# Quotients kept in PSUM, and the feed-forward's layer norm moved into cross-attention

## What was changed

Cross-attention's quotients are made in place in the PSUM bank that holds values and sums, and read from there; the buffers `attn` and `own_tile` go. The layer norm of the feed-forward is computed in cross-attention from xout, one batch late, as pieces "ns" (statistics), "nr" (root and refinement) and "nn" (normalise and peak) in units 2 and 3, on two new positions p6 and p7; the result goes to DRAM as xn, and the running peak stays in SBUF. The block `normalise_and_first_weights` is gone; the gate block starts five steps earlier (n from -5) and prepares all twelve gate weight tiles itself.

```diff
-        PIECES = [[("kt", 3), ("kt", 4), ("kt", 5), ("sv", 1), ("kv", 0), None],
-                  [("qt", 6), ("wo", 0), ("km", 0), ("kv", 1), None, None],
-                  [("qt", 7), ("wo", 1), ("km", 1), ("kv", 2), None, None],
-                  [("km", 2), ("kv", 3), ("qt", 0), ("kv", 4), ("km", 3), None],
-                  [("kv", 5), ("km", 4), ("km", 5), ("kr", 0), ("qt", 1), ("kr", 1)],
-                  [("ks", 0), ("ks", 1), ("wo", 2), ("ks", 2), ("qt", 2), None],
-                  [("kt", 0), ("kt", 1), ("kt", 2), ("sv", 0), ("qt", 3), None],
-                  [("qt", 4), ("wo", 3), None, ("qt", 5), None, None]]
+        PIECES = [[("kt", 3), ("kt", 4), ("kt", 5), ("sv", 1), ("kv", 0), None, None, None],
+                  [("qt", 6), ("wo", 0), ("km", 0), ("kv", 1), None, None, None, None],
+                  [("qt", 7), ("wo", 1), ("km", 1), ("kv", 2), None, None, None, ("ns", 0)],
+                  [("km", 2), ("kv", 3), ("qt", 0), ("kv", 4), ("km", 3), None, ("nr", 0), ("nn", 0)],
+                  [("kv", 5), ("km", 4), ("km", 5), ("kr", 0), ("qt", 1), ("kr", 1), None, None],
+                  [("ks", 0), ("ks", 1), ("wo", 2), ("ks", 2), ("qt", 2), None, None, None],
+                  [("kt", 0), ("kt", 1), ("kt", 2), ("sv", 0), ("qt", 3), None, None, None],
+                  [("qt", 4), ("wo", 3), None, ("qt", 5), None, None, None, None]]
...
-        ORDER = ("m0 a5 s0 l0 p0 s1 m1 w3 w4 w5 a1 p1 m2 s2 p2 s3 a2 z0 m3 n0 s4 a3 p3 s5 a4 x "
+        ORDER = ("m0 a5 s0 l0 p0 p6 s1 m1 w3 w4 w5 a1 p1 p7 m2 s2 p2 s3 a2 z0 m3 n0 s4 a3 p3 s5 a4 x "
                  "p4 w0 w1 w2 p5").split()
-        DVE_ORDER = "m0 l0 m1 p0 m2 p1 m3 p2 x n0 p3 p4 p5".split()
+        DVE_ORDER = "m0 l0 m1 p0 p6 m2 p1 m3 p2 p7 x n0 p3 p4 p5".split()
...
+            def store_normal(b):
+                sp.wait_ge(n_done, at(b, 1, 1))
+                sp.dma_start(xn_v[b], normal[:, :, :]).then_inc(n_out, 16)
...
             def slot(b, u, front, back):
                 if u == 3 and back:
                     store(b - 1)
+                if u == 4 and back:
+                    store_normal(b - 1)
...
-                    wait(pe, attn_done, at(b, U, u - 1))
+                    wait(pe, attn_low, at(b, U, u - 1))
...
-                act.activation(attnt[0][:, u, :], attn[:, :], ACT.Copy).then_inc(attn_high, 1)
+                act.activation(attnt[0][:, u, :], pv_bank[u % 2][:, 0:SEQ], ACT.Copy).then_inc(attn_high, 1)
...
+            def normal_root(b, _):
+                act.wait_ge(n_var_done, at(b, 1, 1))
+                own.done(act.activation(n_root[:, :], n_var[:, :], ACT.Ln))
+                act.activation(n_root[:, :], n_root[:, :], ACT.Exp, scale=-0.5).then_inc(n_root_done, 1)
+
+            def normalise(b, _):
+                act.wait_ge(n_refined, at(b, 1, 1))
+                wait(act, n_peaked, at(b, 1, 0))
+                wait(act, n_out, at(b, 16, 0))
+                for q in range(NQ):
+                    m = act.activation(normal[:, q, :], xout[:, q, :], ACT.Identity, bias=n_offset[:, q:q + 1],
+                                       scale=n_root[:, q:q + 1])
+                m.then_inc(n_done, 1)
...
             def shift(b, u, _):
 
                 dve.wait_ge(spread_done, at(b, U, u + 1))
-                dve.tensor_tensor(q_max[0:4, 2 * u:2 * u + 2, :].rearrange("p h t -> p (h t)"),
-                                  piece_bank[BANK[("x", u)]][0:4, 0:2 * SEQ], own_tile[:, :, :].rearrange("p s t -> p (s t)"),
-                                  ALU.mult).then_inc(shift_done, 1)
+                dve.tensor_tensor(q_max[0:4, 2 * u:2 * u + 2, :].rearrange("p h (q t) -> p (h q) t", q=NQ),
+                                  piece_bank[BANK[("x", u)]][0:4, 0:2 * SEQ].rearrange("p (s t) -> p s t", s=4),
+                                  ident[0:4, 0:4, None].broadcast_to([4, 4, TQ]), ALU.mult).then_inc(shift_done, 1)
 
             def quotients(b, u, _):
                 dve.wait_ge(recip_done, at(b, U, u + 1))
-                own.done(dve.tensor_tensor(excess[:, :], pv_bank[u % 2][:, SEQ:2 * SEQ], recip[:, :], ALU.mult))
-                own.done(dve.scalar_tensor_tensor(excess[:, :], excess[:, :], -2.0, recip[:, :], ALU.add, ALU.mult))
-                wait(dve, attn_low, at(b, U, u))
-                dve.scalar_tensor_tensor(attn[:, :], excess[:, :], -1.0, pv_bank[u % 2][:, 0:SEQ], ALU.mult,
-                                         ALU.mult).then_inc(attn_done, 1)
+                values, sums = pv_bank[u % 2][:, 0:SEQ], pv_bank[u % 2][:, SEQ:2 * SEQ]
+                own.done(dve.tensor_tensor(sums, sums, recip[:, :], ALU.mult))
+                own.done(dve.scalar_tensor_tensor(excess[:, :], sums, -2.0, recip[:, :], ALU.add, ALU.mult))
+                dve.scalar_tensor_tensor(values, excess[:, :], -1.0, values, ALU.mult, ALU.mult).then_inc(attn_done, 1)
 
             def low_attn(b, u, _):
                 dve.wait_ge(attn_high, at(b, U, u + 1))
-                dve.tensor_tensor(attnt[1][:, u, :], attn[:, :], bits(attnt[0][:, u, :]), ALU.subtract).then_inc(attn_low, 1)
+                dve.tensor_tensor(attnt[1][:, u, :], pv_bank[u % 2][:, 0:SEQ], bits(attnt[0][:, u, :]), ALU.subtract).then_inc(attn_low, 1)
...
+            def statistics(b, _):
+                dve.wait_ge(wo_read, at(b, 4, 4))
+                wait(dve, n_refined, at(b, 1, 0))
+                for q in range(NQ):
+                    m = dve.bn_stats(n_stats[:, q, :], xout[:, q, :])
+                own.done(m)
+                for q in range(NQ):
+                    m = dve.bn_aggr(n_moments[:, q, :], n_stats[:, q, :])
+                own.done(m)
+                dve.tensor_scalar(n_var[:, :], n_moments[:, :, 1], LN_EPS, None, ALU.add).then_inc(n_var_done, 1)
+
+            def refine_normal(b, _):
+                dve.wait_ge(n_root_done, at(b, 1, 1))
+                dve.wait_ge(n_var_done, at(b, 1, 1))
+                for q in range(NQ):
+                    m = dve.tensor_scalar(n_newton[:, q:q + 1], n_var[:, q:q + 1], n_root[:, q:q + 1], n_root[:, q:q + 1], ALU.mult, ALU.mult)
+                own.done(m)
+                own.done(dve.tensor_scalar(n_newton[:, :], n_newton[:, :], -0.5, 1.5, ALU.mult, ALU.add))
+                for q in range(NQ):
+                    m = dve.tensor_scalar(n_root[:, q:q + 1], n_newton[:, q:q + 1], n_root[:, q:q + 1], None, ALU.mult)
+                own.done(m)
+                for q in range(NQ):
+                    m = dve.tensor_scalar(n_offset[:, q:q + 1], n_moments[:, q, 0:1], n_root[:, q:q + 1], -1.0, ALU.mult, ALU.mult)
+                m.then_inc(n_refined, 1)
+
+            def normal_peak(b, _):
+                dve.wait_ge(n_done, at(b, 1, 1))
+                own.done(dve.tensor_reduce(n_peak[:, :], normal[:, :, :], AX.X, ALU.max, apply_absolute_value=True))
+                wait(dve, n_peaked, at(b, 1, 0))
+                dve.tensor_tensor(peak_x[0:TQ, :], peak_x[0:TQ, :], n_peak[:, :], ALU.max).then_inc(n_peaked, 1)
...
+                statistics(NB - 1, 0)
+                refine_normal(NB - 1, 0)
+                normal_peak(NB - 1, 0)
...
-def normalise_and_first_weights(nc, arena, ident, sem, x2, xn_dram, w_gate, wg, s):
...
-    NW = 3 * FT - FIRST
+    NW = 3 * FT
+    AHEAD = 5
...
     def tile_at(n, phase):
 
+        if n < 0:
+            t = n + AHEAD + 1 - phase
+            return t if 0 <= t < CTILES else None
         if n % 3 != phase or n < phase:
             return None
         q = n // 3
         return q + CTILES if q + CTILES < 2 * TILES else None
 
-    WSTART = [w - 1 if w < UP else 9 + 3 * (w - UP) for w in range(NW)]
+    WSTART = [w - AHEAD if w < UP else 9 + 3 * (w - UP) for w in range(NW)]
...
-            for t in range(CTILES):
+            for t in range(2):
                 turn_x(t)
-            for n in range(NS):
-                product(n)
+            for n in range(-AHEAD, NS):
+                if n >= 0:
+                    product(n)
                 for w in weights_at(n, 3):
                     turn_w(w)
                 t = tile_at(n, 1)
-                if t is not None and t < TILES:
+                if t is not None and 2 <= t < TILES:
...
-            dve.tensor_reduce(s.peak[:, 0:1], s.peak_x[:, :], AX.X, ALU.max).then_inc(x_peak, 1)
-            dve.wait_ge(x_whole, 1)
-            unit_scale(own, dve, s, 0, (None, 1.0), s.s_x, s.r_x)
-            for t in range(CTILES):
-                quantise_x(t)
-                low(t)
-            for w in weights_at(-1, 0):
-                scales(w)
-            for n in range(LAST):
+            dve.tensor_reduce(s.peak[:, 0:1], peak_x[:, :], AX.X, ALU.max).then_inc(x_peak, 1)
+            for n in range(-AHEAD, LAST):
...
                         low(t)
-                    peak(n)
+                    if n >= 0:
+                        peak(n)
+                    if n == -AHEAD:
+                        dve.wait_ge(x_whole, 1)
```

(65 more changed lines are left out.)

166 lines of the change are left out of this document (8 added, 158 removed).

## What the kernel has to compute

```python
x = x + attn(layernorm(x))                      # 16 heads of 32, rotary, decay, causal
x = x + xattn(ctx, layernorm(x))                # 16 query heads of 64, 4 key heads, RMS norm on q and k
x = x + ffn(layernorm(x))

def ffn(x):                                     # 512 -> 1536 -> 512
    x = act_qdq(x)                              # 16-bit steps of max|x| / 32767, one scale for the whole tensor
    up = act_qdq(x @ lpbq_dequant(w_up).T)
    gate = act_qdq(x @ lpbq_dequant(w_gate).T)
    gate = act_qdq(gate * fixed_qdq_u16(sigmoid(gate)))
    return act_qdq(gate * up) @ lpbq_dequant(w_down).T
```

## Baseline

| what | value |
|---|---|
| time, median of 3 runs | 3635.81 us |
| the profiled execution's own time / its span | 3633.43 us / 3631.8 us |
| PE, DVE, ACT, POOL busy, share of the span | 87%, 68%, 53%, 36% |
| 1400 to 2400 us (inside cross-attention): PE, DVE, ACT, POOL busy | 924.85, 670.37, 492.82, 545.35 us |
| 2690 to 2749 us (norm block): PE, DVE, ACT busy | 4.46, 48.87, 28.71 us |
| granted TensorE clock in these two stretches | 1.00, 0.50 of full |

### Its profile

One profiled execution on the slowest core, in us unless ns is written; L12 is line 12 of the kernel. 1 busy time (PEld: TensorE's weight loads), 2 busy tenths in 40 slices (PEclk: granted clock), 3 DMA queues, 4 the chain that ended last, 5 costly groups with the idle time before them and its releaser, 6 DMA issues. The chain is left out here.

```text
span 3631.8 us, 57783 instructions
## 1 busy us (share of the span) xinstructions
PE 3158.3 (87%) x17440; PEld 2311.0 (64%) x17440; DVE 2460.2 (68%) x4323; ACT 1942.6 (53%) x4463; POOL 1304.6 (36%) x1170
## 2 busy tenths in 40 slices
PE   6999999889489999999999999999955999990699
PEld 4777777567366666666666666666534888780487
DVE  7888888567466666666666666666757665776653
ACT  4677777545344455444455554445434335777763
POOL 3333333223255555555555555555531110000000
PEclk9999999889799999999999999999977999995799
DMA  1111111033311111111111111111034455879674
GB/s 62 42 31 31 31 31 41 26 116 127 98 44 40 45 43 34 42 34 47 39 45 45 32 42 34 47 39 45 18 129 157 142 173 176 281 279 356 244 257 156
DMA packets 286100, 336.09 MB, mean 93 GB/s; under 512 B 137616, under 2 KB 162192, under 8 KB 284304
## 3 DMA queue, kind: packets, MB, share of 16 engines
q1 hardware_dynamic: 281072, 313.58, 27.6%
q0 software_dynamic: 4896, 20.97, 1.5%
HBM read 221.22 MB, written 113.25 MB: 92 GB/s over the span
## 5 line engine op out<-in xcount | busy, mean ns | idle before, releaser
L1570 POOL TENSOR_TENSOR b_summed<-b_summed,b_expo 125x448 f32<-125x448 f32 x512 | 606.2, 1184 | 391.2 <-ACT b_expo L1396 368.2
L1484 DVE TENSOR_REDUCE b_neg_max<-b_max 112x1 fp32r<-112x750 f32 x512 | 480.1, 938 | 386.1 <-PE b_max L1287 384.1
L1396 ACT ACTIVATE b_expo<-b_score 125x448 f32<-125x448 f32 x768 | 405.1, 542 | 524.6 <-PE b_score L1307 512.6
L1287 PE MATMUL b_max<-b_k_split,b_q_twice 128*112 128x512 f32 (+1 forms) x1024 | 299.7, 374 | 78.0 <-DVE b_neg_max L1484 77.7
L1321 PE MATMUL b_pv<-b_expo,b_v 125*64 125x224 f32 x3072 | 349.1, 363 | 0.0
L1307 PE MATMUL b_score<-b_q_twice,b_k_split 128*125 128x448 f32 x768 | 296.7, 386 | 28.7 <-ACT b_expo L1396 28.6
L711 POOL TENSOR_TENSOR a_prob<-a_prob,a_inv_total 112x448 f32<-112x448 f32 (+1 forms) x128 | 164.8, 1309 | 348.6 <-DVE a_inv_total L637 348.6
L1287 PEld LDWEIGHTS b_max<-b_k_split,b_q_twice 128*112 128x112 f32 x1024 | 146.8, 176 | 222.2 <-DVE b_neg_max L1484 152.4
L1307 PE MATMUL b_score<-b_q_max,b_k_max 128*125 128x448 f32 x768 | 281.5, 367 | 0.0
L1321 PEld LDWEIGHTS b_pv<-b_expo,b_v 125*64 125x64 f32 x3072 | 198.7, 137 | 114.9 <-issue 51.7
L75 PE MATMUL d_prod<-f_wd_high,f_d_ot_high 128*128 128x512 f32 x336 | 132.9, 396 | 123.5 <-DVE f_d_ot_low L2444 123.5
(11 more groups left out here) (314 smaller groups left out, 8626.3 us busy)
## 6 DMA issues: line engine op xcount, KB each, us to landing
b_q<-qn SPq DMA_DIRECT2D x512, 56.0 KB, 2.0
b_craw<-in_ctx_t_dram SPq DMA_DIRECT2D x96, 250.0 KB, 2.8
gate<-f_g_out SPq DMA_DIRECT2D x84, 256.0 KB, 2.0
f_g_in<-gate SPq DMA_DIRECT2D x42, 512.0 KB, 4.2
up<-f_g_out SPq DMA_DIRECT2D x72, 256.0 KB, 2.4
f_o_u<-up SPq DMA_DIRECT2D x36, 512.0 KB, 8.6
f_d_p<-gated SPq DMA_DIRECT2D x72, 256.0 KB, 4.4
f_d_u<-up SPq DMA_DIRECT2D x72, 256.0 KB, 4.6
```

The costliest lines, as they stand in the source:

```text
L1287: m = pe.matmul(max_bank[0:TQ, c0:c1], q_twice[:, h, q * TQ:(q + 1) * TQ], k_split[:, j, c0:c1], start=True, stop=True)
L1396: act.activation(expo[place(u, t)][:, :], score_bank[t % 2][0:CW, 0:2 * SEQ], ACT.Exp).then_inc(exp_done, 1)
L1484: dve.tensor_reduce(neg_max[:, s:s + 1], max_bank[0:TQ, 0:CTX], AX.X, ALU.max, negate=True).then_inc(max_done, 1)
L1570: pool.tensor_tensor(summed[u % 2][:, :], first_[:, :], second[:, :], ALU.add).then_inc(summed_done, 1)
```

## Timing with the edit

Change in run time: -2.1%.

The changed kernel takes 3555.98 us (median of 4 runs, 3553.06 to 3556.92), the kernel before 3635.14 us beside it: 79.2 us less. The ratio is 0.9786, with a 95% interval of 0.9774 to 0.9797. One of the four runs of the kernel before took 4748.68 us, in a slow state, and is left out of the ratio; the median of the other three is 3634.47 us.

What follows compares the result with a forecast made beforehand. In cross-attention PE was taken as the bound, busy 925 of 1000 us. From 3636 us, 45 for the turn and some 22 for cross-attention (net 1.4 us over 16 batches) were subtracted: 3569 us, range 3543 to 3594.

Steps and rivals of the forecast that it cites:

- The turn from cross-attention to the gate products: Last b_xout to first g_prod: 36 us forecast against 82, 46 us less, called 45.
- The norm's steps beside PE's path: In cross-attention: normalise ahead of exponents was to add half a microsecond a batch, in units with room.
- The wait for b_neg_max: In cross-attention: shorter quotient operations were to remove a third of PE's wait on DVE, nearly 2 us a batch.
- The other side: In cross-attention: norm steps ahead of maxima and exponents cost PE 128 us, near 3719 us; slower by over 2% given 0.02.

## Review

### Why the prediction came out right, and where a step of it missed

The main cause of the 79 us is twofold, and each half was measured alone. Moving the norm takes 31.3 us (3602.38 us with the old quotients), putting the quotients into PSUM 48.3 us (3585.41 us with the old norm block), and the two add up. Of the 45 us that the turn loses by the move, 12.8 come back in cross-attention and 3.6 behind the first gate product. The predicted time was 3569 us, 13 us above the measured 3556, inside its range. The odds were less good: the prediction gave 0.56 to a change within 2% and 0.42 to one over 2%, and it was 2.1%. By stages, nearly all of the 13 us were missed in cross-attention, which lost 35.5 us where 22 were foretold: 47 gained less 12 for the norm, and not some 30 less 8.

- **The turn from cross-attention to the gate products** (the last b_xout to the first g_prod), foretold as 36 us where there were 82, is 37.9 us: 44.5 us less against the 45 of the sum. Its parts hold too (about 7, 3, 9 and 19 us for the predicted 6, 4, 9 and 17), the last of them by luck. It was an estimate of work (four tiles with the scales, values and low parts of the first weights), but of the 18.6 us between the scale and the first product 6.5 are DVE waiting, through ACT, for POOL's division. With the first two divisions done on DVE that part is 12.9 us and the whole stretch 32.4 us: the work was put 4 us too high, and an unseen wait filled the place.
- **The norm's steps beside PE's path** were to cost half a microsecond a batch, 8 us. They cost 12 us: cross-attention is 12.8 us longer with the norm added alone, and 11.9 us longer when it is added to the new quotients (1659.6 against 1647.8 us). The mechanism is the one named, normalise ahead of exponents: of the eight stretches of a batch one alone is longer, by 0.7 us, and in it PE has a new wait of 0.42 us for the exponentials. Only the size was somewhat larger.
- **The wait for b_neg_max** (the row maxima of the rough scores, which DVE takes for PE): the step "a third of the wait for b_neg_max goes, nearly 2 us a batch" was mis-sized. A batch takes 106 us in the kernel before, so a third of 45.0 us in 1000 is 1.6 us a batch. Over half went, 45.0 to 20.6 us in 1000 with the new quotients alone, and cross-attention lost 47.3 us, 3 us a batch. The prediction took the fraction without asking which of the shortened operations stand ahead of a maximum that PE waits for. The runs show that nearly all of it hangs on one operation and its place. The middle operation of the quotients, with both operands in SBUF, took 863 ns on the mean beside POOL's additions and 391 ns from PSUM; with it alone put back into SBUF, cross-attention is 46.6 us longer. It stands between the shift and the first maximum of the next unit, which PE waits for. The low part of the quotients shrank by 0.24 us a unit and gave at most 2 us in all; done twice it costs 1.3 us, because it stands behind that maximum, where PE has weighted values to do.
- **Length, or the contest of DVE with POOL over SBUF?** With that operation done twice from PSUM, where it takes 391 ns beside POOL too, cross-attention is 28.2 us longer for 0.42 us a unit; the contest costs 46.6 us for 0.46 us a unit. So length at this place costs by itself. The contest costs more because it is uneven, 0.39 to 1.30 us by unit: it adds 3.69 us a batch, all but 0.49 of it in the five units of eight in which PE pays, while of the 3.36 us of the second operation 1.26 fall in the three where PE pays nothing. This is read from the traces.
- **The feed-forward behind the first product** is 3.1 us longer in the changed kernel, and 3.6 us with the norm moved alone, against none with the quotients alone. The prediction had no term for it. 0.7 us of the 3.1 lie between the first and the last gate and up product, 2.1 us between that and the first product with w_down, where the peak of the gated product is found; the cause stays open.
- **The other side**, norm steps that cost 8 us a batch in front of maxima and exponents, was a tenth of that: 0.8 us a batch.

The 863 ns follow a rule of the Trainium skill, page "SBUF — State Buffer", section "Who interferes with whom": a VectorE instruction with two SBUF inputs contends with a GpSimd instruction that reads SBUF, one with at most one SBUF input (outside the two-port modes) does not. The trace agrees: 1.10 us beside POOL and 0.39 us when POOL is idle, and 0.39 us in all 128 executions once one input is in PSUM.

### What to carry to other kernels

Where PE is the bound and waits for DVE, don't count what DVE saves; find the operation whose result PE waits for, and shorten what stands ahead of it in DVE's order: here 0.46 us a unit gave 47 us at one place and 0.24 us a unit gave at most 2 us at another. A DVE operation whose mean is twice that of its neighbours of the same shape deserves a look at POOL in the same stretch, and an operand left in PSUM is enough to free it. A block between two stages that only prepares one tensor can move into a stage whose engines have room; what it leaves behind is the part that waits for the last piece of data, 38 of 82 us here.

### What the runs showed of the hardware

- Taking DVE out of the contest did not make POOL faster: from 1200 to 2200 us the first addition of a unit took 1157 ns on the mean before and 1142 ns after, the others 1188 and 1206 ns, while DVE's product fell from 863 to 391 ns. DVE bore the cost of the contest. A part of it moved on to the next operation with two inputs in SBUF: two b_kn behind the quotients took 1.46 us where they had taken 1.29.
- The all-reduce of one number a partition stands in the turn for far longer than the 0.38 us that the profile shows for it: from the end of DVE's s_peak to the end of the all-reduce it is 8.2 us in the changed kernel (2660.14 to 2668.33) and 7.6 us before (2750.68 to 2758.24), with POOL idle by the profile.
- POOL stood idle for 7.14 us after its all-reduce in the gate block although the scales for its next division had been ready since 2663.89 us, 4 us before the all-reduce. That this idle time lies on the path is shown by the 5.6 us by which the turn became shorter with the first two divisions on DVE. In the kernel before it was hidden, since the first division behind the all-reduce was ready only 10.5 us later. What fills it no run shows. The Trainium skill, page "GPSIMD Engine Reference", section "Instruction dispatch", has the first call to a freshly loaded kernel pay a code load of about 6 us with no instruction visible in the profile; the 7.14 us are of that size.
- The granted TensorE clock fell to half speed in the turn, and stayed there at first whichever length the turn had: 0.53 on the mean over 81 us in the kernel before (2686 to 2767 us) and over 36 us in the changed one (2651 to 2687 us). PE was busy for 8.9 of these 81 us and 6.4 of these 36. The first gate matmuls run at 0.50 and 0.51 of full (1.2 GHz) and take 0.63 us each; they are at full speed (2.4 GHz), with 0.39 us, 4.4 us after the first one in the kernel before and 6.0 us in the changed one. The shorter turn does not save this.
